# Macaron block in fp32: the FFN's normalising moved to ScalarE, and its mixing split in two on VectorE

**Profiler page.** The page is one execution under the profiler, slowest core; times in us unless marked ns, Lnnn a source line. Parts: engine busy times, 40 slices in busy tenths (PEclk is TensorE's granted clock), DMA queues, the critical chain, the costliest instruction groups (busy, mean ns, idle before and its releaser), DMA issues.

```text
span 1184.1 us, 22392 instructions
## 1 busy us (share of the span) xinstructions
PE 1145.2 (97%) x6612; PEld 636.4 (54%) x6612; DVE 979.6 (83%) x1265; ACT 733.3 (62%) x860; POOL 302.4 (26%) x363
## 2 busy tenths in 40 slices
PE   6999989999999999999999999999999999999897
PEld 5777634344334334389767775344344334336885
DVE  4875678999999999977878864989999999998774
ACT  4333278888887887741334343878887887886232
POOL 3033212133233333201011412233243233331110
PEclk9999989999999999999999999999999999999999
DMA  6125753355355261131220348155355265220211
GB/s 244 46 115 197 145 121 45 83 82 93 77 91 88 73 100 63 36 92 37 72 74 1 143 160 133 71 75 98 81 83 92 77 92 87 73 73 20 73 55 53
DMA packets 44164, 104.01 MB, mean 88 GB/s; under 512 B 10368, under 2 KB 18688, under 8 KB 37376
## 3 DMA queue, kind: packets, MB, share of 16 engines
q1 hardware_dynamic: 44096, 103.19, 37.6%
HBM read 60.96 MB, written 25.43 MB: 73 GB/s over the span
## 4 chain that ended last, share of the span: by engine, by line
PE 82%; DVE 5%; DMA 4%; issue 3%; ACT 3%; POOL 2%; SPq 1%; ACTq 0%; DVEq 0%; POOLq 0%
PE pc L616 40%; PE pa L602 6%; PE pd L540 5%; PE pd L602 4%; PE pb L602 4%; PE pd L528 3%; PE pc L514 3%; PE pb L505 3%; PE pd L626 3%; PE pc L728 2%; PE pb L559 2%; PE pc L559 2%; ACT probs L889 1%; PE pa L487 1%; PE pb L728 1%
## 5 line engine op out<-in xcount | busy, mean ns | idle before, releaser
L1233 DVE TENSOR_TENSOR acc<-acc,probs 128x1024 f32<-128x1024 f32 (+3 forms) x512 | 541.3, 1057 | 46.8 <-POOL probs L979 31.6
L616 PE MATMUL pc<-probs,vb 128*64 128x512 f32 (+3 forms) x2560 | 512.5, 538 | 2.8 <-DMA vb<-slots 1.8
L979 POOL TENSOR_SCALAR_AFFINE_SELECT probs<-probs 128x256 f32<-128x256 f32 x256 | 216.4, 859 | 513.0 <-ACT probs L889 512.9
L616 PEld LDWEIGHTS pc<-probs,vb 128*64 128x64 f32 x2560 | 164.2, 137 | 276.4 <-issue 243.3
L889 ACT ACTIVATE probs<-pa 128x1024 f32<-128x1024 f32 x192 | 190.3, 991 | 174.3 <-PE pa L602 160.0
L889 ACT ACTIVATE probs<-pb 128x1024 f32<-128x1024 f32 x192 | 196.7, 1024 | 0.8 <-PE pb L602 0.8
L889 ACT ACTIVATE probs<-pd 128x1024 f32<-128x1024 f32 (+1 forms) x192 | 179.4, 934 | 0.0
L602 PEld LDWEIGHTS pa<-qs,ks 49*128 49x128 f32 x416 | 37.5, 183 | 126.7 <-ACT probs L889 77.0
L602 PE MATMUL pa<-qs,ks 49*128 49x512 f32 (+3 forms) x416 | 94.0, 461 | 3.6 <-DVE slots L1094 2.1
L602 PE MATMUL pb<-qs,ks 49*128 49x512 f32 (+1 forms) x448 | 77.8, 367 | 2.1 <-ACT probs L889 2.1
L1224 DVE TENSOR_TENSOR acc<-probs,probs 128x768 f32<-128x768 f32 (+1 forms) x64 | 76.5, 1195 | 1.3 <-ACT probs L889 0.7
(11 more groups left out here) (139 smaller groups left out, 1519.6 us busy)
## 6 DMA issues: line engine op xcount, KB each, us to landing
vb<-slots SPq DMA_DIRECT2D x16, 1024.0 KB, 9.0
rden<-rden_scratch SPq DMA_DIRECT2D x32, 512.0 KB, 6.3
qs<-qk_scratch SPq DMA_DIRECT2D x96, 128.0 KB
ks<-qk_scratch SPq DMA_DIRECT2D x96, 128.0 KB
qk_scratch<-q_parts SPq DMA_DIRECT2D x8, 1024.0 KB, 4.2
qk_scratch<-k_parts SPq DMA_DIRECT2D x8, 1024.0 KB, 4.2
x_sb<-in_x SPq DMA_DIRECT2D x8, 512.0 KB, 3.7
out<-x_sb SPq DMA_DIRECT2D x8, 512.0 KB, 3.0
```

Source lines behind the costliest of these rows:

```text
L616: last = mm(pc[h * LAT:(h + 1) * LAT, c % 2, off:], vb[par][:, j, h * LAT:(h + 1) * LAT], probs[u % NP_BUF][:, h, at:at + wide(off)], star ...
L979: g.affine_select(out=tile, in_=tile, compare_op=ALU.is_ge, fill=0.0, base=0, pattern=[[0, 2], [1, P]], channel_multiplier=-1).then_inc(ma ...
L1233: v.tensor_tensor(a, a, p[:, :, at:at + wide(off)], ALU.add).then_inc(summed, 1)
```

**Timings so far.**

| quantity | before |
|---|---|
| time, median of 3 runs | 1186.28 us (1185.44 to 1189.51) |
| profiled execution: time; span | 1185.88 us; 1184.1 us |
| TensorE matmul busy | 1145.2 us, 97% of the span |
| VectorE busy | 979.6 us, 83% |
| ScalarE busy | 733.3 us, 62% |
| GpSimd busy | 302.4 us, 26% |
| TensorE's share of the chain that ended last | 82% |

**Reference program.**

```python
def _layernorm(x, axis=-1, eps=1e-05):
    m = jnp.mean(x, axis=axis, keepdims=True)
    v = jnp.var(x, axis=axis, keepdims=True)
    return (x - m) / jnp.sqrt(v + eps)

def ffn(x, W_r, W_k, W_v, mu_r, mu_k):
    x_prev = jnp.concatenate([jnp.zeros((B, 1, C), x.dtype), x[:, :-1, :]], axis=1)
    xr = mu_r * x + (1.0 - mu_r) * x_prev
    xk = mu_k * x + (1.0 - mu_k) * x_prev
    r = jax.nn.sigmoid(jnp.einsum('btc,dc->btd', xr, W_r))
    k = jnp.einsum('btc,dc->btd', xk, W_k)
    k_act = jnp.square(jax.nn.relu(k))
    return r * jnp.einsum('btc,dc->btd', k_act, W_v)

x = x + 0.5 * ffn(_layernorm(x), W_r, W_k, W_v, mu_r, mu_k)
x = x + attention(_layernorm(x), ...)
x = x + 0.5 * ffn(_layernorm(x), W_r, W_k, W_v, mu_r, mu_k)
```

**Modification.** The FFN's three products keep their type. ScalarE normalises (`Identity` with the scale rstd and the bias -mean x rstd), for all three layer norms. GpSimd makes the bias, with two more small operations per chunk. VectorE mixes `x_k` of chunk c + 1 first, then adds chunk c - 1, then mixes `x_r` of c + 1, then takes the statistics; the last chunk's addition ends the FFN. A new semaphore lets the k product start on `x_k` alone. On TensorE the transposes of the next sequence's second chunk move from ahead of the last value product to behind it. The buffers of statistics are guarded by new waits. Unchanged lines are cut short in the diff.

```diff
@@ -127,6 +127,7 @@
...
         y_low = place("y_low", [P, PAIRS, NBLK * P], f32r, slots_bytes)
+        ln_shift = sb("ln_shift", [P, 2, BPC])
         stats = sb("stats", [P, 2, BPC, 6])
@@ -228,9 +229,9 @@
...
         stats_ready, rstd_ready, xn_ready = sem("stats_ready"), sem("rstd_ready"), sem("xn_ready")
-        pool_step = sem("pool_step")
+        pool_step, pow_made, mean_turned = sem("pool_step"), sem("pow_made"), sem("mean_turned")
         xnt_made, xnt_copied = sem("xnt_made"), sem("xnt_copied")
-        mixed = sem("mixed")
+        mixed, k_mixed = sem("mixed"), sem("k_mixed")
         gate_made, gate_ready = sem("gate_made"), sem("gate_ready")
@@ -495,7 +496,7 @@
...
                             transposes(b + 1, 0, 0)
-                    pe.wait_ge(mixed, ff(b, w, c) + 1 + 1)
+                    pe.wait_ge(k_mixed, ff(b, w, c) + 1)
                     pe.wait_ge(k_relu, ff(b, w, c) + 1)
@@ -506,6 +507,7 @@
...
 
+                    pe.wait_ge(mixed, ff(b, w, c) + 1 + 1)
                     pe.wait_ge(gate_ready, ff(b, w, c) + 1)
@@ -518,9 +520,6 @@
...
                         transposes(b, 1, c + 2 - NCH)
-                    elif c == NCH - 1:
-                        with pe.If(b < BATCH - 1):
-                            transposes(b + 1, 0, 1)
                     pe.wait_ge(kact_ready, ff(b, w, c) + 1)
@@ -528,6 +527,9 @@
...
                     last.then_inc(ffn_made, 1)
+                    if w == 1 and c == NCH - 1:
+                        with pe.If(b < BATCH - 1):
+                            transposes(b + 1, 0, 1)
 
@@ -763,6 +765,16 @@
...
 
+            def normalise(b, st, c):
+                turn = ln(b, st, c)
+                act.wait_ge(rstd_ready, turn + 1)
+                if c >= 2 or st > 0:
+                    act.wait_ge(xnt_made, turn - 1)
+                for i in range(BPC):
+                    last = A(xn[c % 2][:, i, :], x_sb[:, c * BPC + i, :], ACT.Identity,
+                             bias=ln_shift[:, c % 2, i:i + 1], scale=rstd[:, c % 2, i:i + 1])
+                last.then_inc(xn_ready, 1)
+
@@ -782,6 +794,8 @@
...
                     A(kact[c % 2][:], kact[c % 2][:], ACT.Square).then_inc(kact_ready, 1)
+                    if c == 0:
+                        normalise(b, 2 * w, 2)
                     if w == 0 and c == 2:
@@ -794,9 +808,15 @@
...
                         copy_xnt(b, 1, c + 2 - NCH)
-                    elif c == NCH - 1:
+                    if c == 0:
+                        normalise(b, 2 * w, 3)
+                    elif w == 0:
+                        normalise(b, 1, c - 1)
+                    elif c >= 2:
                         with act.If(b < BATCH - 1):
-                            copy_xnt(b + 1, 0, 1)
+                            normalise(b + 1, 0, c - 2)
+                            if c == NCH - 1:
+                                copy_xnt(b + 1, 0, 1)
 
@@ -815,6 +835,8 @@
...
             act.sem_inc(den_copied, 2)
+            for c in range(2):
+                normalise(0, 0, c)
             copy_xnt(0, 0, 0)
@@ -846,6 +868,8 @@
...
                         A(sq[what], parts[:, 0].bitcast(fp32), ACT.Square).then_inc(squares, 1)
+                    if c == 0:
+                        normalise(b, 1, NCH - 1)
                     if c + 2 < NCH:
@@ -900,8 +924,10 @@
...
                 high_parts(b, Y_SPLITS[EARLY:])
-                for c in range(2):
-                    copy_xnt(b, 2, c)
+                normalise(b, 2, 0)
+                copy_xnt(b, 2, 0)
+                normalise(b, 2, 1)
+                copy_xnt(b, 2, 1)
                 ffn(b, 1)
@@ -928,16 +954,23 @@
...
 
-            def ln_power(b, st, c):
+            def ln_power(b, st, c, first=False):
 
...
                 wait_alone(pool, stats_ready, turn + 1)
+                if not first:
+                    wait_alone(pool, xn_ready, turn - 1)
                 g.tensor_scalar(rstd[:, c % 2, :], mv[:, c % 2, :, 1], EPS, None, ALU.add).then_inc(pool_step, 1)
+                g.tensor_scalar(ln_shift[:, c % 2, :], mv[:, c % 2, :, 0], -1.0, None, ALU.mult).then_inc(mean_turned, 1)
                 pool.wait_ge(pool_step, turn + 6)
-                g.tensor_tensor(rstd[:, c % 2, :], rstd[:, c % 2, :], eps_half[:], ALU.pow).then_inc(rstd_ready, 1)
+                g.tensor_tensor(rstd[:, c % 2, :], rstd[:, c % 2, :], eps_half[:], ALU.pow).then_inc(pow_made, 1)
+                pool.wait_ge(mean_turned, turn + 1)
+                pool.wait_ge(pow_made, turn + 1)
+                g.tensor_tensor(ln_shift[:, c % 2, :], ln_shift[:, c % 2, :], rstd[:, c % 2, :],
+                                ALU.mult).then_inc(rstd_ready, 1)
 
             for c in range(2):
-                ln_power(0, 0, c)
+                ln_power(0, 0, c, first=True)
             pool.wait_ge(w_high, 2)
@@ -1003,7 +1036,7 @@
...
 
-            def ln_stats(b, st, c, ahead=False):
+            def ln_stats(b, st, c, ahead=False, first=False):
                 if st == 0:
@@ -1013,21 +1046,13 @@
...
                 link(b - 1 if ahead else b, last, alone=True)
+                if not first:
+                    wait_alone(dve, rstd_ready, ln(b, st, c) - 1)
                 for i in range(BPC):
...
 
-            def ln_apply(b, st, c):
-                turn = ln(b, st, c)
-                dve.wait_ge(rstd_ready, turn + 1)
-                if c >= 2 or st > 0:
-                    dve.wait_ge(xnt_made, turn - 1)
-                for i in range(BPC):
-                    last = v.tensor_scalar(xn[c % 2][:, i, :], x_sb[:, c * BPC + i, :], mv[:, c % 2, i, 0:1],
-                                           rstd[:, c % 2, i:i + 1], ALU.subtract, ALU.mult)
-                last.then_inc(xn_ready, 1)
-
-            def mix(b, w, c, ahead=False):
+            def mix_k(b, w, c, ahead=False):
 
@@ -1037,12 +1062,19 @@
...
                 if c >= 2 or ahead:
+                    dve.wait_ge(k_made, ff(b, w, c - 1))
+                link(now, v.tensor_tensor(diff, cur[:, :, 1:CH + 1], cur[:, :, 0:CH], ALU.subtract))
+                for kt in range(KT):
+                    last = v.scalar_tensor_tensor(x_k[c % 2][:, kt, :], diff[:, kt, :], muk[:, kt:kt + 1],
+                                                  cur[:, kt, 0:CH], ALU.mult, ALU.add)
+                last.then_inc(k_mixed, 1)
+
+            def mix_r(b, w, c, ahead=False):
+                if c >= 2 or ahead:
                     dve.wait_ge(gate_made, ff(b, w, c - 1))
-                link(now, v.tensor_tensor(diff, cur[:, :, 1:CH + 1], cur[:, :, 0:CH], ALU.subtract))
-                for dst, mu in ((x_r, mur), (x_k, muk)):
-                    for kt in range(KT):
-                        last = v.scalar_tensor_tensor(dst[c % 2][:, kt, :], diff[:, kt, :], mu[:, kt:kt + 1],
-                                                      cur[:, kt, 0:CH], ALU.mult, ALU.add)
+                for kt in range(KT):
+                    last = v.scalar_tensor_tensor(x_r[c % 2][:, kt, :], diff[:, kt, :], mur[:, kt:kt + 1],
+                                                  xnt[c % 2][:, kt, 0:CH], ALU.mult, ALU.add)
                 last.then_inc(mixed, 1)
@@ -1057,29 +1089,30 @@
...
 
-            def normalise(b, st, c, ahead=False):
-                ln_stats(b, st, c, ahead)
-                ln_apply(b, st, c)
-
...
 
-                normalise(b, 2 * w, 2)
+                ln_stats(b, 2 * w, 2)
                 for c in range(NCH):
                     if c + 1 < NCH:
-                        mix(b, w, c + 1)
-                    if c + 3 < NCH:
-                        normalise(b, 2 * w, c + 3)
+                        mix_k(b, w, c + 1)
+                    if c > 0:
+                        add_ffn(b, w, c - 1)
+                    if c + 1 < NCH:
+                        mix_r(b, w, c + 1)
+                    if c == 0:
+                        ln_stats(b, 2 * w, 3)
                     elif w == 0:
-                        normalise(b, 1, c + 3 - NCH)
+                        ln_stats(b, 1, c - 1)
                     elif c >= 2:
                         with dve.If(b < BATCH - 1):
-                            normalise(b + 1, 0, c - 2, ahead=True)
+                            ln_stats(b + 1, 0, c - 2, ahead=True)
                             if c == NCH - 1:
-                                mix(b + 1, 0, 0, ahead=True)
+                                mix_k(b + 1, 0, 0, ahead=True)
+                                mix_r(b + 1, 0, 0, ahead=True)
                     if w == 0 and c >= 2:
                         lower(b, c - 2)
-                    add_ffn(b, w, c)
+                add_ffn(b, w, NCH - 1)
 
@@ -1098,11 +1131,12 @@
...
                 dve.sem_inc(s, 1)
-            normalise(0, 0, 0)
-            normalise(0, 0, 1)
+            ln_stats(0, 0, 0, first=True)
+            ln_stats(0, 0, 1, first=True)
             dve.wait_ge(w_loaded, 16 * 5)
             dve.wait_ge(consts_set, 3)
-            mix(0, 0, 0)
```

(11 more changed lines are left out.)

**Effect.** Slower: a run takes 1.0% more time than it did.

The kernel with the change takes 1198.16 us (median of 6 runs, 1193.89 to 1205.24), beside 1185.68 us before on the same chip: a ratio of 1.0104, 95% interval 1.007 to 1.0138. It is slower by about 12.5 us, outside the range that was forecast. The profiled execution is the slowest of the six (1205.24 us, span 1203.4), so its stages show somewhat more than the median loss.

What follows compares the result with a forecast made beforehand. The prediction took TensorE to set the pace, with VectorE's order counting only at its few waits. Start plus 0.7, first FFN's end minus 1.3, turn minus 1.3: minus 1.9 to 2.4 us, giving 1183.9 us, range 1180.5 to 1187.5.

Steps and rivals of the forecast that it cites:

- the 1.4 us of normalising saved per chunk: Steady part of an FFN: TensorE's products run without a gap, so the 1.4 us leaving VectorE per chunk win nothing.
- the wait for the last gated product (1.3 us): End of the first FFN: the last addition no longer stands behind other work, so minus 1.3 us.
- the first wait for a normalised tile (1.1 us) goes and the second (2.5) stays nearly whole: Turn between batches: earlier statistics remove the first wait, GpSimd and ScalarE keep the second; minus 1.3 us in all.
- the start costs 0.7 us more: Kernel start: the wait stays, and two more GpSimd steps and a slightly slower ScalarE pass add 0.7 us.
- the GpSimd steps cost 0.25 us each: Normalising chain: two added small GpSimd steps at about 0.25 us each, estimated from GpSimd's 0.23 us addition.
- ScalarE's four passes take little longer than VectorE's 1.38 us: Normalising of a chunk: four ScalarE passes replace VectorE's 1.38 us, at the start called only slightly slower.
- the FFNs behind the start neither gain nor lose, but for the turn: Second batch's FFNs: they lose no time to waits, so nothing is won there.
- the slow product at the turn stays: Behind the turn's wait: a value product of 5.14 us for 3.46 stays slow; without the wait 1.7 us would be won.
- the clock costs nothing new: TensorE's clock: no loss from it in the sum; only the named way to slower has more slow-clock products.
- The way to slower that was named: Several chunks: ScalarE, waiting on GpSimd, delivers late; TensorE waits a microsecond each, slow-clock products follow: 1191 us; slower's chance 0.09.

**Why the prediction was wrong.**

**The main cause.** The change made the kernel slower by 12.5 us (1.04%) because it let VectorE work beside GpSimd in the chain of normalising that TensorE waits for. Before, VectorE applied the normalising itself and so stood idle while GpSimd made rstd, the inverse deviations that it needs. Afterwards it mixed the next chunk meanwhile, and GpSimd's operations took 1.11, 0.70, 1.50 and 0.34 us where they take 0.23, 0.23, 1.04 and 0.20 alone. TensorE's wait for the third chunk became 2.1 us longer at the start and 1.9 us, from nothing, in the second FFN of each sequence, and about 2 us more went at half clock each time. With VectorE held for just these operations at the start of each FFN, and all else as changed, the kernel took 1188.9 us, 0.28% over before and not 1.04%. With the normalising alone put back on VectorE it took 1185.09 us, the same as before (ratio 1.0003).

**That the 1.4 us of normalising saved per chunk are worth nothing in the steady part.** Right. VectorE's busy time fell from 979.6 to 953.0 us, and no run shows anything won by it: TensorE's products already followed one another without a gap.

**That the new order takes the wait for the last gated product (1.3 us) away.** Right: TensorE no longer waits for it, and the first sequence's projections are 1.4 us shorter (75.7 us before, 74.3 after).

**That at the turn to the second sequence the first wait for a normalised tile (1.1 us) goes and the second (2.5) stays nearly whole, minus 1.3 in all.** Wrong in its sum. The first wait fell to 0.4 us and the second, against the forecast, to 0.7, but the first k product of the second sequence, which had no wait, now starts 2.9 us after the work ahead of it, so that the turn's waits add up to 4.1 us in place of 3.6. The prediction did not price the jump of the loop, which took TensorE's sequencer 3.4 to 3.9 us in all five kernels traced. Where the 3.6 us value product stands last ahead of the jump, it hides it (waits of 0.0 and 0.2 us); where the change's transposes of 1 us stand there, it shows (2.9 us, 2.5 with VectorE held, and 0.8 with the normalising back on VectorE, where the tile was ready earlier and the jump began earlier). No run moves these transposes alone, so what this is worth in the time is not shown. It is also a reason why the new order, with the normalising on VectorE, won nothing that the time shows (ratio 1.0003, interval 0.9985 to 1.0021), though the waits for the tile fell from 6.3 to 3.5 us. The clock is another: in that kernel's profile it fell at the start (0.90 over 28 to 45 us), and did not before (1.00).

**That the start costs 0.7 us more.** This term was mis-sized: the third chunk's transposes came 4.5 us later (at 35.58 us, from 31.06), and 2 us more followed at half clock. Of the 4.5, the two GpSimd subtractions of weights ended 2.1 later; the operations of the normalising took 1.7 longer; ScalarE's passes 0.7. The first 2.1 have two sources. The second chunk's normalising now stands on ScalarE ahead of its first copy of a transposed tile, so that the first k product starts at 21.2 us and not 19.7, and the subtractions began 1.3 us later; and beside the mixing they took 1.54 and 4.98 us, alone 1.27 and 4.53.

**That the GpSimd steps cost 0.25 us each, and GpSimd's other steps what they cost before.** This was the step that failed. The estimate was right for an engine that works alone (0.23 and 0.20 us) and was carried to a stretch where VectorE is busy, where the chain from the statistics to the bias took 4.2 us and not the 2.2 that it takes alone. The rows held the hint: before the change all but two of the 24 powers ran while VectorE did nothing, since VectorE was waiting for them. The Trainium skill, page "SBUF — State Buffer", section "Who interferes with whom", says that a VectorE instruction with two inputs in SBUF contends with a GpSimd instruction that reads SBUF, and calls the ports that they share an exclusive lock. The traces agree: GpSimd's addition ended 0.1 us behind the end of the 1.23 us subtraction that began ahead of it. They agree also where it says that one SBUF input does no harm: beside VectorE's splitting of a projection, which reads PSUM and one SBUF tile, GpSimd kept to 0.23 and 1.04 us. By that section's rule this cost could have been forecast before the run.

**That ScalarE's four passes take little longer than VectorE's 1.38 us.** They take 2.07 us, 590 ns each against 409, so each chunk's tile is 0.7 us later by this alone. The Trainium skill, page "ScalarE: Activation LUTs", section "What ACT_TABLE_LOAD costs", gives 186 ns, and 93 for each operand that is a pointer, and 0.833 per element; an estimate from it is 585 ns for 256 elements with a pointed scale and bias, which the trace bears out.

**That the FFNs behind the start neither gain nor lose, but for the turn.** The prediction said so of the second sequence's and gave the first sequence's second FFN no term. Not so: the second FFN of each sequence has a new wait of 1.9 us at the third chunk's transposes, where there had been none. The slack there before was too small for a chain 2.1 us longer (8.96 us behind the first k product in place of 6.88). The last FFN lost 3.8 us in this way, 1.9 by the wait and as much by the clock.

**That the slow product at the turn stays, and that the clock costs nothing new.** The first is right: a product at the turn still took 5.4 us where it takes 3.6 at full clock, though the wait ahead of it was the new one. The second, a term put at nothing, is wrong. The granted clock fell to half at the waits at the start and in both second FFNs: 0.80 over 28 to 45 us, and 0.91 over 556 to 576, against 1.00 in both before. Each fall cost about 2 us, as much again as the 1.9 us wait that it follows. The changed kernel's spans of 1191.9 to 1203.4 us go with mean clocks of 0.989 to 0.980. The Trainium skill, page "TensorE: Matmul & The Clock Gate", section "What's actually happening", calls the lower level what TensorE gets when it is not kept busy; the traces agree, but not at every wait: behind a wait of 1.9 us in the second FFN the kernel with the old order and ScalarE's normalising (1206.58 us) kept its full clock.

**The way to slower that was named,** that tiles come late from a ScalarE which waits for GpSimd and TensorE falls to half clock, is what happened. Its time of 1191 us was too low, and so was its chance of 0.09, because no cause for a slower GpSimd was seen.

**What to carry to other kernels.**

Before work is taken off a VectorE that waits for GpSimd, look at what VectorE will do instead: if that has two SBUF inputs, it delays the very operations that it used to wait for. A short wait in place of work can then be the faster choice. And price an operation on the path by rows where the neighbouring engines are as busy as they will be, not by rows where they stand still.

**What the runs showed of the hardware.**

- GpSimd's small operations on 128x4 elements took 0.23 (addition), 1.04 (power) and 0.20 us (product) alone, and up to 1.2, 1.5 and 1.1 us beside VectorE's two-input operations. It goes both ways: two VectorE mixes, 1.4 us elsewhere, spread over 6.59 us beside GpSimd's two subtractions of 1.54 and 4.98 us, which alone took 1.27 and 4.53.
- Statistics on VectorE (one SBUF input) are no hindrance: a GpSimd product beside them took 0.20 us, as alone.
- Waits of 1.9 to 4.8 us were followed by 2 us of loss at half clock in some places and by none in others; executions of the changed kernel differed by 11 us, mostly in step with their mean clock. The kernel before differed by 4.2 us in the six executions timed beside them, but by 9.3 in the nineteen timed beside the other runs, so a wider spread of the changed kernel is not shown.
- The loop's jump back kept TensorE's sequencer from its next instruction for 3.4 to 3.9 us, and VectorE's for 2.8 to 3.0, in all five kernels. Work queued ahead of it (a 3.6 us product) hid it; 1 us of transposes left TensorE idle for up to 2.9.
